# K loads of causal attention in 1 KB pieces, paced by the scores, with six q and three K slots, later maximum splits and later transposes

## The chip, the cores and the metric

The kernel runs on one core of a Trainium2 chip. The metric is the device time of one execution in microseconds (us). Three executions of the kernel before took 1096.3 to 1099.21 us, with a median of 1096.45 us.

## What is computed

Two transformer layers on a sequence of 1024 tokens with 512 channels, in float32. Layer 0 is causal attention with 32 heads of 16 channels (with rotary embedding and a small adapter of 10 extra keys), followed by a layer norm, a gated lookup block and a second norm. Layer 1 is causal attention with 32 query heads and 8 key heads, a norm, a SwiGLU block and the last norm. What the change touches is the attention core:

```python
# layer 0; layer 1 is alike, with each of 8 key heads shared by 4 query heads
scores = jnp.einsum('bhqd,bhkd->bhqk', q, k) / jnp.sqrt(jnp.asarray(hd, x.dtype))
scores = jnp.where(causal, scores, jnp.asarray(-jnp.inf, x.dtype))
attn = jax.nn.softmax(scores, axis=-1)
y = jnp.einsum('bhqk,bhkd->bhqd', attn, v)
```

## The kernel before, in words

Attention runs once per layer in `attention()`. Heads are worked in 8 groups of 4 (`NG`, `R`); the sequence is cut in two chunks of 512 queries (`CH`). A **unit** is one group and one chunk, so there are 16 units per layer; a unit of chunk 0 has 4 tiles of 128 keys, one of chunk 1 has 8. Each unit goes through two passes over its scores.

**First pass (maxima).** `entry()` on PE multiplies q and k (line 845), adds the causal mask (line 850), and DVE reduces each result to row maxima (line 985). A float32 product is made of bf16 parts: each number is split in three, and six products of parts are stacked along 96 partitions. So q and k stand in SBUF in stacked form, and K's part 0 is needed in three copies, part 1 in two, part 2 in one: `load_k` (line 712) writes 3, 2 and 1 copies in three DMAs. In layer 0 a group of K is 768 KB, in layer 1 192 KB.

**The maxima's way back.** POOL splits a unit's maxima into three bf16 parts (`split_max`, lines 1008 to 1014), PE transposes them (entry `"T"`, line 833), DVE copies the result to `mT` (line 976), and ACT issues a DMA of 12 KB, called the **mT DMA** here (`load_max`, line 942), which writes three more rows under the q parts. With three rows of -1 under K (a memset on POOL, line 1017), the second product gives scores minus their maximum.

**Second pass.** `scores()` on PE (line 870) multiplies q and k again with these rows, ACT takes the exponential (line 930), POOL masks the diagonal tiles with `affine_select` (line 1035), and `values()` (line 888) multiplies by V. The exponentials of a unit are numbered b, 8 of them in chunk 0 and 16 in chunk 1. The first `scores` of a unit waits for its mT DMA (`max_loaded`).

**What sets the order.** The order is computed in Python. PE runs maxima ahead of the scores by `LEAD`: one group and 2500 columns. The `"T"` of unit u stands in the list of unit u+1 at index `TURN_AT`. On ACT, `load_max(u+1)` stands behind the exponential b = 4 of unit u. On POOL, the split of a unit is put as soon as PE will have issued that unit's maxima, among the `affine_select`s of the unit in progress; POOL runs in order, so an `affine_select` behind a split waits for it. On SP (the queue that issues the q and K loads) there are 4 slots each for q and K (`NS`). Three loads stand ahead of the attention block (`load_first`, issued while the adapter still runs, or in the projections of layer 1), the rest of the 4 slots are filled at its start, x follows in one DMA of 2 MB, and then each unit that ends frees a q slot and every second one a K slot:

```python
for u in range(NU):
    if u + NS < NU:
        sp.wait_ge(scores_ready, first_exp[u + 1])
        stacked.load_q(sp, u + NS)
    g, c = divmod(u, CH)
    if c == 1 and g + NS < NG:
        stacked.load_k(sp, g + NS)
```

## Time and profile before

| what | value |
|---|---|
| median of three executions | 1096.45 us (1096.3 to 1099.21) |
| the profiled execution | 1095.61 us, span of its instructions 1093.8 us |
| PE busy | 935.5 us (86%) |
| DVE busy | 672.5 us (61%) |
| ACT busy | 483.1 us (44%) |
| POOL busy | 281.3 us (26%) |
| mean granted TensorE clock | 0.91 |

The layers follow each other: attention of layer 0 fills about 139 to 470 us of the span, attention of layer 1 about 637 to 910 us. An engine's busy share is a mean over all stages; a wait counts only where it stands on the engine that the stage is bound by. PE clock 1.00 is 2.4 GHz, 0.50 is 1.2 GHz.

### The profile page before, as it was taken

How to read it: one execution, taken by the hardware profiler on the slowest of the kernel's cores; microseconds unless marked ns; L12 is line 12 of the kernel's file. 1: busy time of each engine (PE TensorE's matmuls, PEld its weight loads, DVE VectorE, ACT ScalarE, POOL GpSimd, SP SyncE). 2: the span in 40 equal slices, each digit the busy share in tenths (PEclk: the TensorE clock that was granted, in tenths of full speed). 3: DMA queues.
4: the chain of work that ended last, by engine and by line, in shares of the span. 5: the costliest groups of instructions: out<-in, count | busy, mean ns of one | idle time of the engine just before them, and what ended most of it. 6: DMA issues, size and time to landing. Idle time of an engine off the chain costs nothing. (4 is left out here: it accounts for less than half of the span.)

```text
span 1093.8 us, 14661 instructions
## 1 busy us (share of the span) xinstructions
PE 935.5 (86%) x5334; PEld 503.8 (46%) x5334; DVE 672.5 (61%) x1177; ACT 483.1 (44%) x750; POOL 281.3 (26%) x529
## 2 busy tenths in 40 slices
PE   6889948976966999888968869999999988799998
PEld 4557822322322333266536523333333325677766
DVE  5975336645645677168474776777777724835464
ACT  4221401543543566622262214655666663346730
POOL 2554051212212222201524521222222223012300
PEclk9997965889889999899888967999999989999999
DMA  9221144112012000020002330110110001052001
GB/s 312 85 90 59 28 100 128 30 40 59 24 37 58 16 18 15 2 97 1 0 1 70 114 89 16 39 37 24 37 31 17 17 1 39 1 180 78 20 21 58
DMA packets 42233, 57.10 MB, mean 52 GB/s; under 512 B 7280, under 2 KB 30384, under 8 KB 41392
## 3 DMA queue, kind: packets, MB, share of 16 engines
q1 hardware_dynamic: 40528, 55.74, 17.2%
q8 instruction: 45, 0.74, 0.3%
q10 hardware_dynamic: 1632, 0.39, 0.2%
q14 instruction: 28, 0.23, 0.1%
HBM read 43.41 MB, written 12.32 MB: 51 GB/s over the span
## 5 line engine op out<-in xcount | busy, mean ns | idle before, releaser
L985 DVE TENSOR_REDUCE mx<-psum 128x1 f32<-128x512 f32 (+3 forms) x640 | 374.2, 632 | 193.6 <-PE psum L850 137.8
L930 ACT ACTIVATE arena_p<-psum 128x1024 f32<-128x1024 f32 x192 | 173.8, 953 | 190.3 <-PE psum L870 189.0
L845 PE MATMUL psum<-arena_s 96*128 96x512 bf16 (+3 forms) x768 | 235.4, 358 | 21.1 <-DMA arena_s<-k_parts 13.3
L870 PE MATMUL psum<-arena_s 99*128 99x512 bf16 (+3 forms) x768 | 200.8, 347 | 56.1 <-DMA arena_s<-mT 33.0
L930 ACT ACTIVATE arena_x<-psum 128x512 f32<-128x512 f32 (+1 forms) x192 | 121.6, 677 | 96.1 <-PE psum L870 96.0
L845 PEld LDWEIGHTS psum<-arena_s 96*128 96x128 bf16 x768 | 70.2, 101 | 145.3 <-DVE mx L985 76.0
L870 PEld LDWEIGHTS psum<-arena_s 99*128 99x128 bf16 x768 | 58.2, 101 | 146.9 <-ACT arena_p L930 44.2
L1035 POOL TENSOR_SCALAR_AFFINE_SELECT arena_p<-arena_p 128x256 f32<-128x256 f32 x128 | 50.7, 406 | 229.6 <-ACT arena_p L930 229.6
L259 PE MATMUL psum<-x_h,w 128*128 128x512 f32 x224 | 88.8, 460 | 11.5 <-DVE w L476 8.4
L850 PE MATMUL psum<-maskb,ident_b 128*128 128x128 bf16 (+1 forms) x384 | 98.2, 256 | 0.0
L888 PE MATMUL psum<-arena_p,v_grp 128*32 128x512 f32 (+1 forms) x768 | 91.1, 594 | 0.0
L888 PE MATMUL psum<-arena_x,v_grp 128*32 128x256 f32 (+2 forms) x768 | 64.0, 437 | 13.7 <-POOL arena_x L1035 13.7
L259 PEld LDWEIGHTS psum<-x_h,w 128*128 128x128 f32 x224 | 45.4, 203 | 28.5 <-DVE w L476 10.0
L1035 POOL TENSOR_SCALAR_AFFINE_SELECT arena_x<-arena_x 128x256 f32<-128x256 f32 x128 | 50.6, 406 | 22.8 <-ACT arena_x L930 20.2
L1008 POOL CAST mst<-mx 128x16 bf16<-128x16 f32 x32 | 6.3, 196 | 193.8 <-DVE mx L960 100.4
L434 ACT CAST arena_p<-arena_o 128x512 bf16<-128x512 f32 x26 | 16.1, 619 | 86.6 <-DMA q_parts<-arena_p 41.9
L1586 PE MATMUL psum<-x_h,ff_w 128*128 128x512 f32 (+1 forms) x176 | 45.6, 403 | 1.7 <-ACT ff_flags L1643 0.9
L259 PE MATMUL psum<-x_l,w 128*128 128x512 f32 x112 | 46.6, 416 | 0.0
L1123 PE MATMUL psum<-wo_h,yT 128*128 128x512 f32 x128 | 43.8, 403 | 1.6 <-DVE arena_s L1196 1.6
L468 DVE CAST arena_p<-arena_o 128x512 bf16<-128x512 f32 x26 | 32.3, 1241 | 20.8 <-POOL arena_o L542 20.7
L1586 PE MATMUL psum<-x_l,ff_w 128*128 128x512 f32 (+1 forms) x176 | 45.0, 398 | 0.0
L542 POOL TENSOR_TENSOR arena_o<-arena_o,arena_p 128x512 f32<-128x512 f32 x26 | 32.8, 1263 | 44.6 <-ACT arena_p L434 44.6
(202 smaller groups left out, 1238.7 us busy)
## 6 DMA issues: line engine op xcount, KB each, us to landing
q_parts<-arena_p SPq DMA_DIRECT2D x48, 128.0 KB
arena_s<-q_parts SPq DMA_DIRECT2D x32, 192.0 KB, 2.9
ff_raw<-in_w_in SPq DMA_DIRECT2D x11, 512.0 KB, 3.5
arena_s<-q_parts SPq DMA_DIRECT2D x32, 128.0 KB, 3.0
k_parts<-arena_p SPq DMA_DIRECT2D x30, 128.0 KB
arena_w<-in_w SPq DMA_DIRECT2D x12, 256.0 KB, 6.4
arena_s<-k_parts SPq DMA_DIRECT2D x8, 384.0 KB
ff_wd_raw<-in_w_down SPq DMA_DIRECT2D x1, 2560.0 KB, 11.4
```

Source lines behind the costliest of these rows:

```text
L259: last = pe.matmul(out, lhs[i](k), rhs[j](k), start=k + n == 0, stop=k == KC - 1 and n == 2)
L468: dve.tensor_copy(parts[:, n % 2, 1, :], t_cos[:, n % 2, :]).then_inc(mid_ready, 1)
L542: pool.tensor_tensor(t_cos[:, s, :], rotated(n), parts[:, s, 0, :], ALU.subtract)\
L845: last = pe.matmul(psum[:, bank, width * n:width * n + width], q_st[0:KS, b % NS, 512 * r + P * i:512 * r + P * i + P], k_st[0:KS, g % NS, ...
L850: last = pe.matmul(psum[:, bank, 0:width * n].rearrange("p (h k) -> p h k", h=n) [:, :, width - P:width], ident_b[:, :], maskb[:, :].rearr ...
L870: last = pe.matmul(psum[:, 2 * (n % 2) + t, o:512], k_st[0:KM, g % NS, at:at + P], q_st[0:KM, u % NS, 512 * r + o:512 * r + 512], start=Tr ...
L888: last = pe.matmul(psum[32 * r:32 * r + VW, 6, o:512], v_grp[:, u // CH % 2, kt, r if layer == 0 else 0, :], pr[(n + r // 2) % NP_RING][:, ...
L930: act.activation(pr[n % NP_RING][:, :, o:512], psum[:, 2 * (n % 2):2 * (n % 2) + 2, o:512], ACT.Exp, scale=scale).then_inc(exp_ready, 1)
L985: dve.tensor_reduce(mx[:, b % 2, kc, col:col + 4 * len(heads) - 3:4], src, AX, ALU.max)\
L1035: pool.affine_select(out=tri, in_=tri, compare_op=ALU.is_ge, fill=0.0, base=0, pattern=[[0, 2], [1, P]], channel_multiplier=-1).then_inc(m ...
L1123: last = pe.matmul(psum[:, 5, :], yT_hl[i][:, t % 2, k, :], w_out[j][:, k, :], start=k + n == 0, stop=k == KC - 1 and n == 2)
L1586: last = pe.matmul(psum[0:rows[i], 2 * (n % 3) + u, :], ff.w_hl[a][:, i % 2, col:col + rows[i]], x_hl[b][:, k, 512 * c:512 * c + 512], sta ...
```

## The change

It has five parts. (1) `load_k` loads one chunk of 512 keys of one copy per DMA: in layer 0 twelve DMAs of 64 KB per group, each of 64 rows of 1 KB, written as 16 partitions x 4 heads x 512; in layer 1 six DMAs per group (3, 2 and 1 copies for each chunk). PE waits for K per chunk. (2) Six q slots and three K slots. (3) SP paces the loads: the K of group g+3 goes out in the first unit of group g+1, in portions that wait for 0, 2, 4 and 6 scores of that unit; q loads follow at 9 and 17 scores; x comes in eight DMAs of 256 KB in group 6. (4) POOL's split of a unit is due three entries later. (5) The transpose `"T"` stands at index 6 of a chunk 0 list and 8 of a chunk 1 list, 4 before. Three K slots instead of four also take one memset away.

```diff
-NS = 4
+NS, NK = 6, 3
...
-        self.k_loaded = [ph.sem(f"k_loaded{s}") for s in range(NS)]
+        self.k_loaded = [[ph.sem(f"k_loaded{s}{c}") for c in range(CH)] for s in range(NK)]
+        self.k_count = 96 if layer == 0 else 48
...
-    def load_k(self, sp, g):
-
-        for kp, (j0, n) in enumerate(((0, 3), (3, 2), (5, 1))):
-            sp.dma_start(
-                self.k[D * j0:D * (j0 + n), g % NS, :],
-                self.k_parts[kp, :, self.kr * g:self.kr * g + self.kr, :]
-                .rearrange("(o d) h t -> o d (h t)", o=1).broadcast_to([n, D, self.kr * T]))\
-                .then_inc(self.k_loaded[g % NS], 16)
+    def load_k(self, sp, g, c, copies=range(6)):
+
+        cs = slice(512 * c, 512 * c + 512)
+        dst = self.k[:, g % NK, :].rearrange("p (h t) -> p h t", t=T)
+        for kp, rows in enumerate(((0, 1, 2), (3, 4), (5,))):
+            heads = self.k_parts[kp, :, self.kr * g:self.kr * g + self.kr, cs]
+            if self.kr == 1:
+                if 0 not in copies:
+                    return
+                n = len(rows)
+                sp.dma_start(dst[D * rows[0]:D * (rows[0] + n), 0, cs],
+                             heads.rearrange("d h t -> h d t").broadcast_to([n, D, 512]))\
+                    .then_inc(self.k_loaded[g % NK][c], 16)
+                continue
+            for j in rows:
+                if j in copies:
+                    sp.dma_start(dst[D * j:D * j + D, :, cs], heads).then_inc(self.k_loaded[g % NK][c], 16)
...
         self.load_q(sp, 0)
-        self.load_k(sp, 0)
+        self.load_k(sp, 0, 0)
         self.load_q(sp, 1)
+        self.load_k(sp, 0, 1)
...
-    TURN_AT = 4
+    TURN_AT = (6, 8)
...
-            out.insert(min(TURN_AT, len(out)), "T")
+            out.insert(TURN_AT[steps[b][0]] if b < NU else 0, "T")
...
-            for g in range(2, NS):
-                stacked.load_k(sp, g)
-            if x_load:
-                sp.dma_start(x_load[0], x_load[1]).then_inc(x_load[2], 16)
-            for u in range(NU):
-                if u + NS < NU:
-                    sp.wait_ge(scores_ready, first_exp[u + 1])
-                    stacked.load_q(sp, u + NS)
-                g, c = divmod(u, CH)
-                if c == 1 and g + NS < NG:
-                    stacked.load_k(sp, g + NS)
+            stacked.load_q(sp, 4)
+            for g in range(-1, NG - 1):
+                base = first_exp[CH * g + CH]
+                for c in range(CH):
+                    for n in range(2 if g + NK < NG else 0):
+                        if g >= 0 or c + n:
+                            sp.wait_ge(scores_ready, base + 4 * c + 2 * n)
+                        stacked.load_k(sp, g + NK, c, range(3 * n, 3 * n + 3))
+                for u, at in ((CH * g + 1 + NS, 9), (CH * g + CH + NS, 17)):
+                    if u < NU:
+                        sp.wait_ge(scores_ready, base + at)
+                        stacked.load_q(sp, u)
+                if x_load and g == NG - 3:
+                    for t in range(NT):
+                        sp.wait_ge(scores_ready, base + 2 * t + 2)
+                        sp.dma_start(x_load[0][:, t, :], x_load[1][:, t, :]).then_inc(x_load[2], 16)
...
-                    if c == 0:
-                        pe.wait_ge(k_loaded[g % NS], 48 * (g // NS + 1))
+                    pe.wait_ge(k_loaded[g % NK][c], stacked.k_count * (g // NK + 1))
...
-            for s in range(NS):
+            for s in range(NK):
                 pool.memset(k_st[KS:KM, s, :], -1.0).then_inc(rows, 1)
...
-                    while split < NU and first_entry[split + 1] <= issued_by(u, max(0, 2 * b - 4)):
+                    while split < NU and min(first_entry[split + 1] + 3, first_entry[NU]) \
+                            <= issued_by(u, max(0, 2 * b - 4)):
                         split_max(split)
```

The order on SP, one group of layer 0 (line 704 or, after, 705 loads q; 712 or 726 loads K). Before:

```order
L704 DMA arena_s<-q_parts 48x4x512 [waits att0_scores_ready]
L704 DMA arena_s<-q_parts 32x4x512
L704 DMA arena_s<-q_parts 16x4x512
L712 DMA arena_s<-k_parts 48x1x4096
L712 DMA arena_s<-k_parts 32x1x4096
L712 DMA arena_s<-k_parts 16x4096
```

With the change:

```order
L726 DMA arena_s<-k_parts 16x4x512 [waits att0_scores_ready]
L726 DMA arena_s<-k_parts 16x4x512 x2
L726 DMA arena_s<-k_parts 16x4x512 [waits att0_scores_ready]
L726 DMA arena_s<-k_parts 16x4x512 x2
L726 DMA arena_s<-k_parts 16x4x512 [waits att0_scores_ready]
L726 DMA arena_s<-k_parts 16x4x512 x2
L726 DMA arena_s<-k_parts 16x4x512 [waits att0_scores_ready]
L726 DMA arena_s<-k_parts 16x4x512 x2
L705 DMA arena_s<-q_parts 48x4x512 [waits att0_scores_ready]
```

Three K loads without a wait of their own became four portions of three, each behind a wait, and they now stand ahead of the q load.

The order on POOL in a chunk 0 unit of layer 0 (lines 1008 to 1014, after 1024 to 1030, are a split; 1035, after 1052, masks). Before:

```order
L1035 AFFINE_SELECT arena_x<-arena_x 128x2x128 [waits att0_exp_ready] x3
L1008 CAST mst<-mx 128x16 [waits att0_qk_ready,att0_max_joined]
L1010 TENSOR_TENSOR md<-mx,mst 128x16 [waits att0_max_high]
L1012 CAST mst<-md 128x16 [waits att0_max_rest]
L1014 TENSOR_TENSOR mst<-md,mst 128x16 [waits att0_max_mid]
L1035 AFFINE_SELECT arena_x<-arena_x 128x2x128 [waits att0_exp_ready]
L1035 AFFINE_SELECT arena_p<-arena_p 128x2x128 [waits att0_exp_ready] x4
```

With the change:

```order
L1052 AFFINE_SELECT arena_x<-arena_x 128x2x128 [waits att0_exp_ready] x4
L1024 CAST mst<-mx 128x16 [waits att0_qk_ready,att0_max_joined]
L1026 TENSOR_TENSOR md<-mx,mst 128x16 [waits att0_max_high]
L1028 CAST mst<-md 128x16 [waits att0_max_rest]
L1030 TENSOR_TENSOR mst<-md,mst 128x16 [waits att0_max_mid]
L1052 AFFINE_SELECT arena_p<-arena_p 128x2x128 [waits att0_exp_ready] x4
```

The last mask of a unit, which stood behind the split, now stands ahead of it. Only at the last split of a layer does one mask still stand behind it.

The order on PE where a chunk 1 unit is worked (line 833, after 850, is the transpose; 845 and 861 maxima, 870 and 886 scores, 888 and 904 values). Before:

```order
L870 MATMUL psum<-arena_s_54 128x512 x2
L845 MATMUL psum<-arena_s_54 128x512
L833 MATMUL psum<-ident_b_61,mst0 48x128
L845 MATMUL psum<-arena_s_54 128x128 x2
L850 MATMUL psum<-maskb_62,ident_b_61 128x256
L870 MATMUL psum<-arena_s_54 128x512 x2
L845 MATMUL psum<-arena_s_54 128x128 x2
```

With the change:

```order
L886 MATMUL psum<-arena_s_54 128x512 x2
L861 MATMUL psum<-arena_s_54 128x128 x2
L866 MATMUL psum<-maskb_62,ident_b_61 128x256
L886 MATMUL psum<-arena_s_54 128x512 x2
L861 MATMUL psum<-arena_s_54 128x512 x2
L850 MATMUL psum<-ident_b_61,mst0 48x128
L886 MATMUL psum<-arena_s_54 128x512 x2
```

The transpose went behind four more maxima (two of 128x256 columns, two of 512) and behind two more pairs of scores. In a chunk 0 unit it went behind two more.

## Rows read from the trace of the kernel before

**Rows 1.** Who waited for whom, whole span: total us, times, longest us.
```profile
PE psum L870 <- DMA arena_s<-mT: 33.0, 5, 8.0
PE psum L888 <- POOL arena_x L1035: 13.7, 16, 1.6
PE psum L845 <- DMA arena_s<-k_parts: 13.3, 1, 13.3
```
**Rows 2.** Sums by stretch: us, PE, PEld, DVE, ACT, POOL busy; clock, DMA share, GB/s.
```profile
188.12:214.13 26.01, 21.71 (x138) 8.01 (x137) 15.32 (x27) 13.61 (x17) 4.54 (x13) 0.87 0.11 30
214.13:377.86 163.73, 126.97 (x873) 49.56 (x872) 94.80 (x173) 76.74 (x104) 33.52 (x100) 0.87 0.15 40
377.86:408.94 31.08, 29.00 (x219) 11.59 (x218) 23.65 (x44) 18.97 (x26) 8.38 (x25) 1.00 0.11 27
...
672.87:692.96 20.09, 19.39 (x138) 7.33 (x137) 15.28 (x27) 13.39 (x17) 4.22 (x13) 1.00 0.09 22
...
724.04:755.13 31.09, 29.00 (x219) 11.59 (x218) 23.66 (x44) 18.97 (x26) 8.06 (x25) 1.00 0.12 34
```
**Rows 3.** Timeline of SP: the q load that marks a group's start; start us, us.
```profile
214.13 1.26 SPq L704 DMA_DIRECT2D arena_s<-q_parts  x3
```
**Rows 4.** Timelines of ACT and PE around one stall of layer 0.
```profile
261.37 0.73 ACTq L942 DMA_DIRECT2D arena_s<-mT  x1
...
265.16 0.22 PE L850 MATMUL psum<-maskb,ident_b 128*128 128x128 bf16 x1
272.90 1.03 PE L870 MATMUL psum<-arena_s 99*128 99x512 bf16 x2 [7.53 <-DMA arena_s<-mT]
```
**Rows 5.** Sums by stretch during K and q loads, columns as in rows 2.
```profile
219.00:225.00 6.00, 5.58 (x51) 2.55 (x52) 4.05 (x8) 2.56 (x5) 2.65 (x7) 1.00 0.20 64
226.00:228.00 2.00, 0.00 (x0) 0.00 (x0) 0.09 (x1) 0.00 (x0) 0.00 (x0) 0.95 0.82 203
726.50:730.00 3.50, 2.48 (x28) 1.06 (x28) 2.00 (x6) 1.18 (x2) 2.26 (x8) 1.00 0.28 77
```
**Rows 6.** The page's DMA issues: KB each, median us from issue to landing (q loads).
```profile
arena_s<-q_parts SPq DMA_DIRECT2D x32, 64.0 KB, 3.0
```
**Rows 7.** Timelines of SP, PE and POOL at the start of layer 0's attention.
```profile
130.79 1.31 SPq L704 DMA_DIRECT2D arena_s<-q_parts  x3
...
152.26 0.37 PE L845 MATMUL psum<-arena_s 96*128 96x128 bf16 x2 [13.33 <-DMA arena_s<-k_parts]
...
139.82 10.41 POOL L1017 MEMSET arena_s<- 3x4096 bf16 x3 [33.94 <-POOLq L244]
...
159.60 0.20 POOL L1008 CAST mst<-mx 128x16 bf16<-128x16 f32 x1 [5.24 <-DVE mx L985]
```
**Rows 8.** Timelines of POOL and PE at the start of layer 1's attention.
```profile
637.18 2.73 POOL L1017 MEMSET arena_s<- 3x1024 bf16 x3 [3.74 <-POOLq L244]
...
637.37 0.37 PE L845 MATMUL psum<-arena_s 96*128 96x128 bf16 x2 [2.72 <-PEq L244]
```
**Rows 9.** Timelines of POOL and PE at a split in layer 1.
```profile
727.50 0.20 POOL L1008 CAST mst<-mx 128x16 bf16<-128x16 f32 x1 [5.00 <-DVE mx L960]
...
728.51 0.41 POOL L1035 TENSOR_SCALAR_AFFINE_SELECT arena_x<-arena_x 128x256 f32<-128x256 f32 x1
...
728.97 0.42 PE L888 MATMUL psum<-arena_x,v_grp 128*32 128x128 f32 x8 [0.82 <-POOL arena_x L1035]
```
**Rows 10.** Timelines of ACT and PE, mT DMA and next scores in layer 1.
```profile
731.27 0.73 ACTq L942 DMA_DIRECT2D arena_s<-mT  x1
...
735.12 0.59 PE L870 MATMUL psum<-arena_s 99*128 99x512 bf16 x2
```
**Rows 11.** Timelines of PE and ACT at a chunk 1 transpose, and the page's DVE group.
```profile
739.36 0.24 PE L833 MATMUL psum<-ident_b,mst 128*48 128x128 bf16 x1
...
745.21 1.02 ACT L930 ACTIVATE arena_x<-psum 128x1024 f32<-128x1024 f32 x1 [1.69 <-PE psum L870]
...
L985 DVE TENSOR_REDUCE mx<-psum 128x1 f32<-128x512 f32 (+3 forms) x640 | 374.2, 632 | 193.6 <-PE psum L850 137.8
```

More of the change, by code:

```diff
@@ L689, in __init__ @@
         self.kr = R if layer == 0 else 1
-        self.q = view(arena_s, 0, [NS, R * 512], BF16)
-        self.k = view(arena_s, 16384, [NS, self.kr * T], BF16)
+        self.k = view(arena_s, 0, [NK, self.kr * T], BF16)
+        self.q = view(arena_s, 24576 if layer == 0 else 8192, [NS, R * 512], BF16)
         self.q_loaded = [ph.sem(f"q_loaded{s}") for s in range(NS)]
-        self.k_loaded = [ph.sem(f"k_loaded{s}") for s in range(NS)]
+        self.k_loaded = [[ph.sem(f"k_loaded{s}{c}") for c in range(CH)] for s in range(NK)]
+        self.k_count = 96 if layer == 0 else 48
     def wait_stored(self, engine):
@@ L808, in _ @@
             stacked.load_q(sp, 2)
-            stacked.load_k(sp, 1)
+            for c in range(CH):
+                stacked.load_k(sp, 1, c)
             stacked.load_q(sp, 3)
-            for g in range(2, NS):
-                stacked.load_k(sp, g)
-            if x_load:
-                sp.dma_start(x_load[0], x_load[1]).then_inc(x_load[2], 16)
-            for u in range(NU):
-                if u + NS < NU:
-                    sp.wait_ge(scores_ready, first_exp[u + 1])
-                    stacked.load_q(sp, u + NS)
-                g, c = divmod(u, CH)
-                if c == 1 and g + NS < NG:
-                    stacked.load_k(sp, g + NS)
+            stacked.load_q(sp, 4)
+            for g in range(-1, NG - 1):
+                base = first_exp[CH * g + CH]
+                for c in range(CH):
+                    for n in range(2 if g + NK < NG else 0):
[10 more added lines that the diff above has]
+                        sp.dma_start(x_load[0][:, t, :], x_load[1][:, t, :]).then_inc(x_load[2], 16)
         @block.tensor
@@ L846, in entry @@
                                      q_st[0:KS, b % NS, 512 * r + P * i:512 * r + P * i + P],
-                                     k_st[0:KS, g % NS, at:at + width], start=n == 0, stop=kc < c)
+                                     k_st[0:KS, g % NK, at:at + width], start=n == 0, stop=kc < c)
                 if kc == c:
@@ L863, in scores @@
                     if u == 0:
-                        pe.wait_ge(rows, NS)
+                        pe.wait_ge(rows, NK)
                 if n >= 2:
@@ L869, in scores @@
                     at = T * key_head(r) + P * kt
-                    last = pe.matmul(psum[:, 2 * (n % 2) + t, o:512], k_st[0:KM, g % NS, at:at + P],
+                    last = pe.matmul(psum[:, 2 * (n % 2) + t, o:512], k_st[0:KM, g % NK, at:at + P],
                                      q_st[0:KM, u % NS, 512 * r + o:512 * r + 512], start=True, stop=True)
@@ L1014, in split_max @@
                 pool.tensor_tensor(low, md[:, :], mid, ALU.subtract).then_inc(max_ready, 1)
-            for s in range(NS):
+            for s in range(NK):
                 pool.memset(k_st[KS:KM, s, :], -1.0).then_inc(rows, 1)
-            pool.wait_ge(rows, NS)
+            pool.wait_ge(rows, NK)
             load_v(0)
@@ L1194, in _ @@
                     if layer == 0 and t == 0:
-                        dve.wait_ge(x_loaded, 16)
+                        dve.wait_ge(x_loaded, 16 * NT)
                     dve.tensor_tensor(h[:, t % 2, :], psum[:, 5, :], x_tok[:, t, :], ALU.add).then_inc(z_added, 1)
```

## The prediction

> **What bounds the kernel now.** I read the list of waits first, then sums by stretch, then timelines at the places that they name. In the waits [rows 1] the reader is to see that PE, the busiest engine, lost 33.0 us in five waits for the mT DMA, 13.3 us in one wait for K, and 13.7 us in 16 waits for POOL's masks. The sums by stretch [rows 2] have their edges where SP issues the q load that a finished unit sets free; [rows 3] is one such edge. The last group of layer 0 that has no K load beside it, 377.86 to 408.94, takes 31.08 us, just what a group of layer 1 takes (31.09). The four groups before it, each with a K load, take 163.73 us together, 40.9 each. In both kinds the other engines do the same work per group; the quick groups have PE busy 29.00 of 31.08 us at clock 1.00, so PE bounds them. The slow ones have a mean clock of 0.87: each has a stall and after it a stretch at 1.2 GHz.
>
> The stall itself is in [rows 4]: ACT issues the mT DMA at 261.37, PE has done all else at 265.38 and starts the scores only at 272.90, 11.5 us after a DMA of 12 KB was issued. [Rows 5] say what the DMA engines did in the same place of the group before: in six microseconds beside the K load only 0.20 of the 16 engines were busy, that is three, at 64 GB/s; while q loads ran, 0.82 of them, at 203 GB/s. So K's 8 KB rows crowd on about three engines, and mT waits among them. In layer 1 the K load is a quarter as long (0.28 busy for 3.5 us) and is over before mT is issued [rows 5, 10].
>
> **The change part by part.** The profiled execution took 1095.61 us, 0.84 below the median of 1096.45, and the sum is made against it.
>
> *K at the start.* PE's first maxima of layer 0 wait 13.33 us for all of K's first group [rows 7]. Now they wait for q and for six DMAs of 64 KB, issued right behind q's first three. Three q issues take SP 1.31 us [rows 7], 0.44 each, so the nine end at 130.79 + 9 x 0.44 = 134.8, and a q load of the same size and shape lands 3.0 us after its issue [rows 6]: 137.8. That is before the block begins, which POOL's first instruction puts at 139.82 [rows 7]; SP's 18 issues end at 138.7, also before it. In layer 1 PE began 0.19 us after POOL [rows 8], so PE can begin at 140.0 and gains 152.26 - 140.0 = 12.3 us. POOL holds some of it: three memsets take 10.41 us [rows 7], so it is free at 150.2, while the first unit's maxima, which took 159.60 - 152.26 = 7.3 us, end at 147.3. The split comes up to 3 us late, its transpose stands four maxima later (4 x 374.2/640 = 2.3 us of DVE, [rows 11]), and I take off 0.5: **-11.8 us**, bounds -8 (K lands 4 us later than q did) and -12.3.
>
> *The second unit of layer 0.* It took 26.01 us, its counterpart in layer 1 20.09 [rows 2], with one of the five stalls in it. With K and the 2 MB of x out of the way: **-5.9 us**.
>
> *The four groups.* 163.73 - 4 x 31.08 = **-39.4 us** [rows 2]. This includes the half clock after each stall, which goes with it. The DMAs that take the place of the three K loads are twelve per group; SP needs 12 x 0.44 = 5.2 us of a 31 us group for them, and SP has nothing else but three-DMA q loads. K is late for nobody: the portions wait for 0, 2, 4 and 6 of a group's 24 scores, some 7 us into it, and PE's maxima of group g+3 begin 2500 of 18432 columns before the end of group g+1, some 27 us into it. Even at the old pace of 768 KB at 64 GB/s, 12 us, K would be there. The q loads at 9 and 17 scores and x in group 6 have a group and more of room.
>
> Here a rule speaks against the change. A 64 KB q load lands in 3.0 us [rows 6] and q moves at 203 GB/s [rows 5], while the 768 KB K load in large rows moves at 64: in this trace the smaller pieces are the quicker ones. The Trainium skill, page "DMA: Bandwidth & Descriptors", section "Rules for kernel authors", advises to coalesce small transfers into one large one, since under 64 KB one pays mostly overhead; by that rule K would get slower and this term would be nothing, 1070 us in all instead of 1031.
>
> *POOL's split behind the mask.* POOL waits 5.00 us for DVE in a split, the mask behind it starts at 728.51 though its input was ready before, and PE idles 0.82 us for it [rows 9]. Such a gap of 0.82 is there in twelve groups, six per layer, and one of 1.6 in the last group of each layer; they are 13.0 of the 13.7 us in [rows 1]. With the mask ahead of the split the twelve go: **-9.8 us**. In the last group one mask still stands behind the split, so I leave the 1.6s. Bounds: -8 (an ACT wait is next in line) and -13 (the last two go too).
>
> *The later transpose.* In chunk 1 it comes four maxima, 2.3 us of DVE, later: from 739.36 to about 741.7, and ACT, which has the mT DMA behind exponential b = 4, would wait for it until about 742.3. ACT's next exponentials then end about 0.7 us late, and ACT idles 1.69 us after them, before 745.21 [rows 11]. Cover: that idle time; cost **0**, and 0.7 x 14 = 10 us if it were gone.
>
> *mT among the new pieces.* The mT DMA of a chunk 0 unit is issued after exponential 4, and portions of K go out at 4 and 6 scores (in layer 1 the second chunk at 4), so they now meet. In layer 1 PE takes the scores 735.12 - 731.27 = 3.85 us after the issue and without idling [rows 10]; with 3.0 us to land, 0.85 is to spare, and the transpose two maxima later takes up to 1.2 of that: I take 0.5, which leaves 0.35. From above: if mT waits out two portions of 192 KB at 203 GB/s, 1.9 us, six groups of layer 0 lose 1.55 each; if it waits out 96 KB at 77 GB/s, 1.25 us, six of layer 1 lose 0.9 each: 15 us. From below: nothing. A gain is excluded, since a DMA can't land sooner for company. I take **+2 us**, near the lower end, because 203 GB/s leaves free time on every engine between portions.
>
> Sum: -11.8 - 5.9 - 39.4 - 9.8 + 2 = -64.9; 1095.61 - 64.9 = 1030.7, forecast **1031 us**.
>
> **The rivals.**
> *A. mT is still held, by less.* The upper bound above: 1031 - 2 + 15 = 1044 us, decided by whether mT lands over 0.35 us later than alone. For it: portions and mT are now issued within 2 us of each other; before, K's issue ended 4 us ahead of mT's [rows 3, 4]. Against: short pieces. Layer 1's K still names its 3 or 2 copies as outermost dimension, and the 12 KB of mT are written as 3 x 16 rows. A rule of the same page makes this worse (section "Why a DMA increments its semaphore by 16 and not by 1"): a DMA uses as many engines as divide both slowest dimensions, the lowest numbered first, which would put mT and K's copies on the same three; the 0.20 and 0.28 of [rows 5] agree with three. Chance 0.14.
> *B. ACT waits behind the transpose* and the cover is not there: 1031 + 10 = 1041 us. For it: ACT has load_max in the middle of its stream. Against: 1.69 us of idle time. Chance 0.05.
> *C. The pieces don't spread.* If the 64 KB pieces also sit on three engines, a portion of 192 KB at 64 GB/s takes 3 us and two hold mT 6 us: six groups of layer 0 lose 5.65 less the 2 us already counted, 1031 + 32 = 1063. For it: a piece writes only 16 partitions. Against: the third q load of every unit has the same shape and lands in 3.0 us [rows 6]. Chance 0.04.
> *D. Slower than before.* mT is held in both layers as long as it was by 8 KB rows: layer 0 keeps its 45.3 us, and six groups of layer 1 get the 40.9 - 31.1 = 9.8 us that four groups of layer 0 had: 1095.6 + 59 - 11.8 - 9.8 = 1133 us. It decides where mT comes more than about 6 us late in each of the twelve groups with K. For it: mT and K meet closer than before. Against: layer 1's whole K passed in 3.5 us [rows 5]. Chance 0.03.
> *E. Nothing changes*, because the five waits were not K's doing: no end within 3 us of 1096 without some other loss as large as the gains at the start. Against: the group without a K load has no stall [rows 2]. Chance 0.02.
>
> **How the numbers follow.** Forecast 0.72, A 0.14, B 0.05, C 0.04, D 0.03, E 0.02. A measurement of this kernel tells 0.3%, 3.3 us, from no change. Faster: 0.72 + 0.14 + 0.05 + 0.04 = 0.95; within 0.3%: 0.02; slower: 0.03. Low end: start -0.5, POOL -3.2, mT -2 and 3 us of the remaining 1.3 us per group in which PE idles: 1022. High end: rival A and the start at its worst, 1044 + 3.8 = 1048. This leaves out C, D and E, 0.09, and the far tails.
>
> **What would show it.** No wait of PE for mT over 1 us, and K's wait at the start gone or under 2 us; first maxima of layer 0 at 140 to 142 us of the span; groups of both layers at about 30.3 us, all at clock 1.00 between starts; waits of PE for masks down to some 4 us in total; DMA share above 0.2 but short while K loads. Wrong would be: groups of layer 0 at 32 us and more with waits for mT (A or C), groups of layer 1 above 31.1 (A, B or D), ACT idle before an mT issue longer than PE's slack (B).

## The result and the profile after

| what | before | after |
|---|---|---|
| median of four executions each | 1097.83 us (1096.3 to 1101.05) | 1028.47 us (1025.11 to 1030.47) |
| the profiled execution, its span | 1095.61, 1093.8 us | 1025.11, 1023.4 us |
| PE busy | 935.5 us (86%) | 922.8 us (90%) |
| mean granted clock | 0.91 | 0.93 |

The ratio is 0.936, with an interval of 0.933 to 0.940: faster by 69.4 us in the medians, 70.5 in the profiled executions. In the changed kernel's list of waits, the columns as in [rows 1], these are the longest that are left on PE in the attention, beside 4.5 us in two waits where its blocks begin:

```profile
PE psum L886 <- ACT arena_p L946: 10.9, 40, 0.7
PE psum L886 <- ACT arena_x L946: 6.5, 20, 0.8
PE psum L904 <- POOL arena_x L1052: 3.9, 4, 1.6
```

The 33.0 us for mT and the 13.3 us for K of [rows 1] have no successor here. The masks' 13.7 us in 16 waits are 3.9 in four. A K piece now lands 2.2 us after its issue, by the page's DMA issues (KB each, median us):

```profile
arena_s<-k_parts SPq DMA_DIRECT2D x96, 64.0 KB, 2.2
```

To see where the 70 us come from, both traces are cut where a group's first exponential starts: group 0, groups 1 to 4, 5 and 6, and the last group of layer 0, then group 0, groups 1 to 6 and the last group of layer 1. First the kernel before, then the changed one; columns as in [rows 2].

```profile
179.57:215.12 35.55, 30.90 (x182) 11.11 (x181) 18.71 (x32) 19.02 (x25) 7.38 (x20) 0.80 0.11 35
215.12:378.85 163.73, 126.97 (x873) 49.56 (x872) 94.80 (x173) 76.74 (x105) 33.52 (x100) 0.87 0.15 40
378.85:441.01 62.16, 57.99 (x437) 23.18 (x436) 47.31 (x87) 37.95 (x52) 16.77 (x50) 1.00 0.08 21
441.01:469.53 28.52, 22.58 (x155) 6.14 (x153) 2.38 (x6) 18.91 (x26) 7.07 (x20) 0.88 0.00 1
664.38:693.95 29.57, 28.51 (x182) 10.42 (x181) 18.67 (x32) 18.79 (x25) 7.07 (x20) 0.88 0.06 16
693.95:880.45 186.50, 173.99 (x1309) 69.52 (x1308) 141.96 (x259) 113.82 (x156) 48.38 (x150) 1.00 0.12 29
880.45:909.91 29.46, 23.07 (x155) 6.05 (x153) 2.37 (x6) 18.95 (x26) 7.06 (x20) 0.88 0.00 1
```

```profile
167.76:197.00 29.24, 27.41 (x182) 10.42 (x181) 18.57 (x32) 18.57 (x26) 7.87 (x21) 0.94 0.18 49
197.00:316.05 119.05, 115.43 (x873) 47.42 (x872) 93.81 (x173) 76.22 (x104) 34.05 (x100) 1.00 0.21 55
316.05:375.59 59.54, 57.73 (x437) 23.70 (x436) 46.91 (x87) 38.11 (x53) 16.62 (x49) 1.00 0.21 57
375.59:405.82 30.23, 24.27 (x155) 6.25 (x153) 2.37 (x6) 18.90 (x26) 7.10 (x20) 0.83 0.00 1
600.49:630.33 29.84, 28.89 (x182) 10.69 (x181) 18.57 (x32) 18.79 (x25) 7.55 (x21) 0.87 0.12 32
630.33:809.08 178.75, 173.28 (x1309) 71.10 (x1308) 140.75 (x259) 114.35 (x157) 48.76 (x149) 1.00 0.10 27
809.08:839.32 30.24, 24.28 (x155) 6.25 (x153) 2.37 (x6) 18.91 (x26) 7.10 (x20) 0.83 0.00 1
```

Row by row: -6.3, -44.7, -2.6, **+1.7**, +0.3, -7.75, **+0.8**. The four groups of layer 0 that had stalls now run at clock 1.00 and take 119.05/4 = 29.76 us each, as the groups of layer 1 do (178.75/6 = 29.79); before, the groups without a stall took 31.08. Only the last groups got clearly longer, at a mean clock of 0.83 in place of 0.88; whether the change did this is taken up below. The start of layer 0 is left, on SP, PE and POOL of the changed kernel:

```profile
129.81 1.31 SPq L705 DMA_DIRECT2D arena_s<-q_parts  x3
...
136.38 2.78 SPq L726 DMA_DIRECT2D arena_s<-k_parts  x6
...
139.75 0.27 PE L861 MATMUL psum<-arena_s 96*128 96x128 bf16 x2 [1.78 <-PEq L244]
...
139.56 10.41 POOL L1033 MEMSET arena_s<- 3x4096 bf16 x3 [34.69 <-POOLq L244]
...
151.79 0.27 PE L850 MATMUL psum<-ident_b,mst 128*48 128x128 bf16 x1 [1.86 <-POOL mst L1030]
```

From the first q issue to PE's first maxima it takes 139.75 - 129.81 = 9.9 us and no longer 152.26 - 130.79 = 21.5 [rows 7]. PE then waits 1.86 us at the first transpose for POOL, and the first exponential comes 167.76 - 129.81 = 37.95 us after the first issue instead of 48.78: -10.8. With -1.0 ahead of the first issue and nothing between and behind the layers (-0.2, +0.2) the rows add up to the -70.4 us of the span.

### The profile page after: what moved, and what is told of

Same layout as the page of the kernel before. It is cut to its first block and busy times, and to the rows that moved or that the text cites. A ratio compares the mean times of both kernels' runs of the same rounds, so it can differ in the third digit from the quotient of the medians.

```text
span 1023.4 us, 14774 instructions
## 1 busy us (share of the span) xinstructions
PE 922.8 (90%) x5334; PEld 503.9 (49%) x5334; DVE 669.7 (65%) x1177; ACT 482.9 (47%) x750; POOL 278.9 (27%) x527
## 5 line engine op out<-in xcount | busy, mean ns | idle before, releaser
L861 PE MATMUL psum<-arena_s 96*128 96x512 bf16 (+3 forms) x768 | 227.7, 354 | 7.8 <-PEq L244 4.5
L886 PE MATMUL psum<-arena_s 99*128 99x512 bf16 (+3 forms) x768 | 193.4, 336 | 19.9 <-ACT arena_p L946 10.9
L886 PEld LDWEIGHTS psum<-arena_s 99*128 99x128 bf16 x768 | 55.0, 99 | 106.8 <-ACT arena_p L946 44.8
L904 PE MATMUL psum<-arena_x,v_grp 128*32 128x256 f32 (+2 forms) x768 | 59.2, 422 | 3.9 <-POOL arena_x L1052 3.9
L259 PEld LDWEIGHTS psum<-x_h,w 128*128 128x128 f32 x224 | 46.1, 206 | 28.5 <-DVE w L476 9.7
L904 PEld LDWEIGHTS psum<-arena_p,v_grp 128*32 128x32 f32 x768 | 21.0, 114 | 47.3 <-issue 39.0
```

The costliest lines, as they stand in the source:

```text
L259: last = pe.matmul(out, lhs[i](k), rhs[j](k), start=k + n == 0, stop=k == KC - 1 and n == 2)
L861: last = pe.matmul(psum[:, bank, width * n:width * n + width], q_st[0:KS, b % NS, 512 * r + P * i:512 * r + P * i + P], k_st[0:KS, g % NK, ...
L886: last = pe.matmul(psum[:, 2 * (n % 2) + t, o:512], k_st[0:KM, g % NK, at:at + P], q_st[0:KM, u % NS, 512 * r + o:512 * r + 512], start=Tr ...
L904: last = pe.matmul(psum[32 * r:32 * r + VW, 6, o:512], v_grp[:, u // CH % 2, kt, r if layer == 0 else 0, :], pr[(n + r // 2) % NP_RING][:, ...
```

## The experiments

All ratios are to the kernel before, run on the same chip. The first issue of layer 0 lies at 129 to 136 us of the span in these profiles, though the code ahead of it is the same; so starts are counted from that issue or from the begin of the attention's block, and single parts are read from the length of groups.

**Spread at the old pace.** The kernel before; layer 0's K in 64 KB pieces, all twelve of a group issued at the old time (here and below PE's count on K's semaphore follows the number of DMAs).

```diff
+        if self.kr == R:
+            dst = self.k[:, g % NS, :].rearrange("p (h t) -> p h t", t=T)
+            for c in range(CH):
+                cs = slice(512 * c, 512 * c + 512)
+                for kp, copies in enumerate(((0, 1, 2), (3, 4), (5,))):
+                    for j in copies:
+                        sp.dma_start(dst[D * j:D * j + D, :, cs],
+                                     self.k_parts[kp, :, self.kr * g:self.kr * g + self.kr, cs])\
+                            .then_inc(self.k_loaded[g % NS], 16)
+            return
```

> The kernel before, with one thing changed: layer 0's K is loaded copy by copy in twelve DMAs of 64 KB, 1 KB rows, in place of three of 768 KB together with 8 KB rows. Slots, times of issue, x, POOL's splits and the transposes stay as before. Theory (K's rows sat on three DMA engines and mT waited among them; spread over all engines they pass before mT is issued): the five waits for mT go, groups 2 to 5 of layer 0 take 31.1 us like the group without a K load (-39.4), the second unit of layer 0 takes 20 to 23 us (-3 to -6), PE's first maxima of layer 0 come at 140 to 142 us of the span (-10 to -12): 1038 to 1046 us. Rival (it was the pace: a whole K at once is too much beside mT in whatever form): K at the start gains, but the groups with a K load stay above 35 us: 1065 to 1085 us.

Measured: 1047.19 us, ratio 0.954 [0.951, 0.958]. PE's list has no wait for mT. Groups 1 to 4, and four microseconds beside the K load:

```profile
202.30:326.67 124.37, 116.01 (x873) 46.34 (x872) 94.57 (x173) 75.91 (x105) 33.68 (x100) 1.00 0.20 53
265.00:269.00 4.00, 2.98 (x32) 1.28 (x31) 2.81 (x7) 2.12 (x3) 1.83 (x7) 1.00 0.70 170
```

163.73 - 124.37 = 39.4 us, the forecast term to the decimal. The loads now fill 0.70 of the engines where it was 0.20 [rows 5]. The pace was not needed for this.

**8 KB rows, but the 16 rows outermost.** The kernel before; only the shape of the DMA differs.

```diff
+        if self.kr == R:
+            for kp, copies in enumerate(((0, 1, 2), (3, 4), (5,))):
+                for j in copies:
+                    sp.dma_start(self.k[D * j:D * j + D, g % NS, :],
+                                 self.k_parts[kp, :, self.kr * g:self.kr * g + self.kr, :]
+                                 .rearrange("d h t -> d (h t)")).then_inc(self.k_loaded[g % NS], 16)
+            return
```

> The kernel before, with one thing changed: layer 0's K is loaded copy by copy, six DMAs of 16 rows of 8 KB each, so that the outermost dimension is the 16 rows and not the 3 or 2 copies. The packets are not cut into 1 KB. Theory (it is the number of engines): nearly all of the gain of the run with 1 KB pieces at the old pace, 1038 to 1050 us, with waits for mT under 3 us each because a long row ahead of mT on each of 16 engines costs less than a microsecond. Rival (it is the length of the rows): mT still waits as in [rows 1], groups near 40 us, 1075 to 1096 us.

Measured: 1050.21 us, ratio 0.955 [0.951, 0.959], the same as with 1 KB rows. Groups 1 to 4, and five microseconds of K load:

```profile
207.69:332.01 124.32, 115.98 (x873) 46.33 (x872) 94.55 (x173) 75.89 (x105) 33.53 (x100) 1.00 0.26 53
240.50:245.50 5.00, 3.98 (x38) 1.92 (x37) 3.49 (x10) 2.22 (x5) 2.67 (x9) 1.00 0.94 143
```

So the length of the rows was not the harm: with 8 KB rows on nearly all engines (0.94) PE has no wait for mT in the list, and only 1.4 us for K at the start. The Trainium skill, page "DMA: Bandwidth & Descriptors", section "Rules for kernel authors", says that a leading broadcast of c copies confines a DMA to at most c engines. These runs agree: with the copies outermost 0.20 of the 16 engines were busy, some three [rows 5], without them 0.70 and 0.94.

**Few engines, 2 KB rows.** The kernel before; K in twelve DMAs a group, copies still outermost.

```diff
+        if self.kr == R:
+            dst = self.k[:, g % NS, :].rearrange("p (h t) -> p h t", t=T)
+            for r in range(R):
+                for kp, (j0, n) in enumerate(((0, 3), (3, 2), (5, 1))):
+                    sp.dma_start(dst[D * j0:D * (j0 + n), r, :],
+                                 self.k_parts[kp, :, R * g + r:R * g + r + 1, :]
+                                 .rearrange("d h t -> h d t").broadcast_to([n, D, T]))\
+                        .then_inc(self.k_loaded[g % NS], 16)
+            return
```

> The kernel before with layer 0's K cut into twelve DMAs a group, one head of 3, 2 or 1 copies each, rows of 2 KB, copies still outermost, at the old time. Few engines as before, but shorter rows; SP needs some 7 us for the issues, the three engines some 12 us for the bytes. Theory (few engines, and bytes queued ahead of mT): waits for mT of 3 to 8 us stay, groups of 35 to 41 us, 1065 to 1100 us. Rival (length of the rows: mT's packets take turns with K's, and a 2 KB turn is short): waits under 1 us, groups of 31 to 32 us, 1050 to 1062 us.

Measured: 1071.55 us, ratio 0.974 [0.966, 0.981]. The waits stay, shorter; groups 1 to 4 lose 140.75 - 124.37 = 16.4 us to them and to the clock behind them:

```profile
PE psum L879 <- DMA arena_s<-mT: 13.4, 5, 2.8
```
```profile
215.61:356.36 140.75, 122.34 (x873) 48.27 (x872) 94.73 (x173) 76.55 (x104) 33.67 (x100) 0.95 0.17 47
254.00:262.00 8.00, 5.96 (x54) 2.58 (x52) 4.97 (x10) 2.94 (x6) 3.37 (x10) 1.00 0.23 77
```

The longest wait is 2.8 us, under the 3 to 8 that was written down. Two things changed with the row length: there are twelve issues in place of three, and they take SP 7.6 us, in one group from 251.21 to 258.84, so that a part of K isn't issued yet when mT is, at 257.14. Which of them shortened the waits isn't shown; on 0.23 of the engines the two together don't cure it.

**The old K load, later.** The kernel before; the three large DMAs go out 16 scores into the next group, behind that unit's mT.

```diff
-                if c == 1 and g + NS < NG:
+                if layer == 1 and c == 1 and g + NS < NG:
                     stacked.load_k(sp, g + NS)
+                if layer == 0 and c == 0 and 1 <= g and g - 1 + NS < NG:
+                    sp.wait_ge(scores_ready, first_exp[u + 1] + 8)
+                    stacked.load_k(sp, g - 1 + NS)
```

> The kernel before with layer 0's K in the same three large DMAs with 8 KB rows, but issued 16 scores into the next group, behind the issue of that unit's mT, so that some 17 us pass before the next mT. Theory (mT waited because K's rows were queued on its engines when it was issued; form and size are harmless when they don't meet): the four waits of groups 2 to 5 go, those groups take 31.1 us; the start stays (first maxima 152) and the second unit of layer 0 stays at 26 us: 1056 to 1060 us. Rival (8 KB rows on few engines do harm wherever they run, as to q): groups above 33 us, 1068 us or above.

Measured: 1058.55 us, ratio 0.962 [0.954, 0.969]; groups 1 to 4:

```profile
213.96:338.34 124.38, 116.02 (x873) 46.33 (x872) 94.61 (x173) 75.91 (x105) 33.66 (x100) 1.00 0.19 51
```

In these groups the slow load does no harm, since it doesn't meet an mT. The start, which this edit leaves alone, keeps its waits: 12.9 us for K and one of 3.3 us for mT in the second unit. The stall needed both: few engines, and K queued shortly ahead.

**Few engines at the new pace.** The changed kernel, pieces of one head with the copies outermost.

```diff
-            for j in rows:
-                if j in copies:
-                    sp.dma_start(dst[D * j:D * j + D, :, cs], heads).then_inc(self.k_loaded[g % NK][c], 16)
+            if rows[0] in copies:
+                n = len(rows)
+                for r in range(R):
+                    sp.dma_start(dst[D * rows[0]:D * (rows[0] + n), r, cs],
+                                 heads[:, r:r + 1, :].rearrange("d h t -> h d t").broadcast_to([n, D, 512]))\
+                        .then_inc(self.k_loaded[g % NK][c], 16)
```

> The changed kernel, with layer 0's K in the same 1 KB rows, the same slots and the same pace, but each DMA takes one head of 3, 2 or 1 copies with the copies as outermost dimension (12 DMAs a chunk). Theory (it is the number of engines): the pieces sit on three engines, at 64 GB/s a portion of 192 KB takes 3 us and more; waits of PE for mT come back, groups of layer 0 with a K load take 33 to 40 us, the first maxima come 4 to 8 us later; 1045 to 1085 us. Rival (it is the length of the rows, and the pace): no waits for mT, groups of 29.8 us as in the changed kernel, 1028 to 1033 us (the start perhaps 2 us later for SP's issues).

Measured: 1035.95 us, ratio 0.943 [0.940, 0.946]. A miss for the theory as written: no waits for mT, and groups 1 to 4 of 119.26/4 = 29.8 us. SP's row and POOL's first tell why, and where most of the loss arose:

```profile
211.99:331.25 119.26, 115.61 (x873) 47.34 (x872) 93.78 (x173) 76.22 (x105) 33.89 (x100) 1.00 0.20 55
```
```profile
153.27 10.41 POOL L1036 MEMSET arena_s<- 3x4096 bf16 x3 [47.81 <-POOLq L244]
...
210.99 16.16 SPq L727 DMA_DIRECT2D arena_s<-k_parts  x24
```

The 24 issues of a group take SP 16.2 us, 768 KB in 16.2 us is 49 GB/s, less than the 64 that three engines moved [rows 5], so not much can be queued. At the start the 24 issues stand ahead of the attention's block, which begins 153.27 - 135.28 (the first q issue here) = 18.0 us after the first issue and not 9.75. Whether 1 KB rows on few engines would hold mT if issued at once wasn't tried.

**POOL's splits and the transposes: both back, then each alone.** The changed kernel with the old lines in place of the new:

```diff
-                    while split < NU and min(first_entry[split + 1] + 3, first_entry[NU]) \
-                            <= issued_by(u, max(0, 2 * b - 4)):
+                    while split < NU and first_entry[split + 1] <= issued_by(u, max(0, 2 * b - 4)):
...
-            out.insert(TURN_AT[steps[b][0]] if b < NU else 0, "T")
+            out.insert(min(TURN_AT, len(out)), "T")
```

The last pair, with TURN_AT = 4, puts the transposes back, the first pair the splits. Both back:

> The changed kernel with POOL's splits and PE's transposes at the places of before (parts 4 and 5 undone); K in pieces, the pace and the slots stay. Theory (these two parts alone made the groups without stall shorter by 1.3 us, more than the 0.82 of the prediction): groups 1 to 6 of both layers take 31.0 to 31.1 us again, the last groups are 1 to 2 us shorter, 1040 to 1045 us. By the prediction's term: +9.8, 1038 us, groups of 30.6. Rival (the slots and the pace of the loads did a part): groups stay below 30.5 us, 1030 to 1036 us.

Only the transposes back (the new splits alone):

> The changed kernel with the transposes at their old place (four entries into the next unit) and POOL's splits at the new one. Theory (the later split alone removes the 0.82 us gap, the rest of the 1.32 us comes from the later transpose): groups 1 to 6 of both layers take 30.1 to 30.4 us; the split now ends behind the place of the old transpose, so PE and DVE may wait for POOL's mst there instead. If the split did it all: 29.8 us, the time of the changed kernel, 1028 us. If the transposes must move with the splits: PE waits for mst in every unit, groups of 31 us and more, 1040 us or above.

Only the splits back (the new transposes alone):

> The changed kernel with POOL's splits at their old place (ahead of the mask) and the transposes at the new one, 6 or 8 entries into the next unit. Theory (the 0.82 us gap is the split's alone): the gap at the mask stays, groups of 30.6 to 31.1 us, 1037 to 1043 us. Rival (the later transpose is what counts): groups of 29.8 to 30.2 us, 1028 to 1033 us.

Measured: 1043.45 us, ratio 0.950 [0.947, 0.952], with both back; 1032.47, 0.938 [0.930, 0.947], with the new splits alone; 1032.99, 0.939 [0.932, 0.946], with the new transposes alone. The stretches are groups 1 to 4, in this order with both back, with the new splits alone and with the new transposes alone:

```profile
204.63:328.95 124.32, 115.97 (x873) 46.34 (x872) 94.56 (x173) 75.89 (x104) 33.54 (x100) 1.00 0.20 53
```
```profile
200.16:320.28 120.12, 115.05 (x873) 47.17 (x872) 94.61 (x173) 75.90 (x105) 34.03 (x100) 1.00 0.21 55
```
```profile
197.81:321.08 123.27, 116.36 (x873) 46.62 (x872) 93.82 (x173) 76.22 (x104) 33.54 (x100) 1.00 0.20 53
```

A quarter of each is one group, and the parts add up: 31.08 with both back, -1.05 for the splits (30.03), -0.26 for the transposes (30.82), -1.32 for both (29.76). With the later transposes twelve waits of PE's scores for ACT go, one a group, 5.6 us in the list; with both back, then with the transposes alone:

```profile
PE psum L886 <- ACT arena_x L946: 12.1, 32, 0.8
```
```profile
PE psum L886 <- ACT arena_x L946: 6.5, 20, 0.8
```

The slots and the pace of the loads changed these groups by nothing: 124.32 us here, 124.37 in the first run.

**A better order on POOL.** In the changed kernel the last group of a layer still has the mask behind a split, and stretches of it run at half clock. PE's rows there, and the sums of two of its stretches:

```profile
379.32 0.50 PE L904 MATMUL psum<-arena_x,v_grp 128*32 128x128 f32 x8 [1.58 <-POOL arena_x L1052]
...
382.77 3.22 PE L904 MATMUL psum<-arena_p,v_grp 128*32 128x512 f32 x16
...
392.94 3.45 PE L904 MATMUL psum<-arena_p,v_grp 128*32 128x512 f32 x16
```
```profile
379.91:384.23 4.32, 3.82 (x17) 0.91 (x19) 0.22 (x1) 2.66 (x5) 2.04 (x6) 0.50 0.01 3
392.86:397.18 4.32, 4.32 (x21) 0.92 (x20) 0.00 (x0) 1.42 (x3) 0.00 (x0) 0.60 0.00 0
```

PE idles 1.58 us, then values of 16 matmuls take 3.22 us at 1.2 GHz, and later the clock falls again. The first edit moves three things: the first transpose, the first split, and, by the last line, the split of a layer's last unit:

```diff
-            out.insert(TURN_AT[steps[b][0]] if b < NU else 0, "T")
+            out.insert((TURN_AT[steps[b][0]] if b > 1 else 4) if b < NU else 0, "T")
...
             for s in range(NK):
+                if s == NK - 1:
+                    pool.wait_ge(rows, s)
+                    split_max(0)
+                    pool.wait_ge(max_ready, 1)
                 pool.memset(k_st[KS:KM, s, :], -1.0).then_inc(rows, 1)
...
-            split = 0
+            split = 1
...
-                    while split < NU and min(first_entry[split + 1] + 3, first_entry[NU]) \
+                    while split < NU and (split < NU - 1 or u >= NU - 2) and min(first_entry[split + 1] + 3, first_entry[NU]) \
```

> The changed kernel with three places in POOL's order: the split of the last unit comes behind the last mask of the unit before, so that this mask waits for no split; the first split of a layer comes ahead of the last memset and of the first copy of V; its transpose stands 4 and not 8 entries into the second unit. Theory (the first transpose waited 1.86 us for POOL, PE idled 1.58 us in each last group, and that idle time is what brings the clock down to 1.2 GHz there): start 1.5 to 2.5 us shorter, last groups 28.5 us and not 30.24: 1022 to 1026 us. Rival (the clock falls in the last groups whatever POOL does, and DVE, not the transpose, sets the start): 1026 to 1029 us.

Measured: 1018.12 us, ratio 0.925 [0.923, 0.928]. More than expected at the ends. At the start the first exponential comes 171.40 - 134.08 = 37.3 us after the first issue, against 37.95, but here the attention's block, which POOL's first memset opens, begins late itself, 10.4 us after that issue and not 9.75:

```profile
144.44 6.96 POOL L1037 MEMSET arena_s<- 3x4096 bf16 x2 [40.19 <-POOLq L244]
```

Counted from there it is 171.40 - 144.44 = 27.0 us, in the changed kernel 167.76 - 139.56 = 28.2: the start did gain, 1.2 us where 1.5 to 2.5 were expected. Then the last line alone was run, with the rest as in the changed kernel:

> The changed kernel with one condition changed: the split of a layer's last unit comes only behind the last mask of the unit before. Theory (the whole gain of the run with three places in POOL's order is this one: the last groups took 24.6 us there and not 30.24, and the start gained nothing): last groups 24.6 us in both layers, start as in the changed kernel, 1016 to 1019 us. Rival (the first split and transpose gave a part): 1020 us or more, or last groups above 26 us.

Measured: **1016.54 us**, ratio 0.924 [0.922, 0.927]: about 12 us under the changed kernel for one condition. The last groups of both layers, and the values that took 3.22 us:

```profile
376.45:401.06 24.61, 19.64 (x155) 5.85 (x153) 2.37 (x6) 18.93 (x26) 6.62 (x19) 1.00 0.00 1
806.06:830.66 24.60, 19.64 (x155) 5.86 (x153) 2.37 (x6) 18.93 (x26) 6.62 (x19) 1.00 0.00 1
```
```profile
381.36 1.71 PE L904 MATMUL psum<-arena_p,v_grp 128*32 128x512 f32 x16
```

The start is the changed kernel's again, 28.2 us from the block's begin to the first exponential; what the first edit gains there doesn't show in the medians. The wait of 1.58 us is gone, in its place PE waits 0.67 us for POOL at the last transpose, and PE stays at 2.4 GHz: 5.6 us a layer here. But where the wait stands, the last group takes anything from 28.5 to 30.3 us in these profiles, whatever else is done to the kernel. The first line is layer 0's last group in the run with few engines at the new pace, the second in the run with the old K load later, whose splits and transposes are the old ones:

```profile
390.78:419.30 28.52, 22.61 (x155) 6.15 (x153) 2.37 (x6) 18.91 (x26) 7.07 (x20) 0.88 0.00 1
400.52:430.76 30.24, 24.33 (x155) 6.25 (x153) 2.38 (x6) 18.91 (x26) 7.09 (x20) 0.83 0.00 1
```

So the condition is worth 3.9 to 5.6 us a layer, and it isn't shown that the change made layer 0's last group 1.7 us longer. This version beats both kernels.

**Two more on top of the first edit.** Scores of a layer's first unit ahead of the second unit's maxima:

```diff
-        return sum(1 for n in reached if n <= done + LEAD)
+        lead = LEAD
+        if u == 0:
+            first = unit_columns[0] + 3500
+            lead = first + (LEAD - first) * min(slot, 5) // 5
+        return sum(1 for n in reached if n <= done + lead)
...
+            if layer == 1:
+                stacked.wait_stored(act)
             load_max(0)
```

> The same, and PE issues the scores of each layer's first unit some six entries after the end of its own maxima and not behind all maxima of the second unit; the rest of these is spread over the first five slots (in layer 1 ACT waits for the stores of q and K first). Theory (at a layer's start DVE is the bound for about 15 us while PE and ACT wait, and five exponentials fit beside it): 3 to 5 us less per layer than without it, 1014 to 1020 us. Rival (PE stands in the exponentials' waits and DVE goes idle by as much): within 2 us of the run without it.

Measured: 1020.78 us, ratio 0.930 [0.927, 0.933]; nothing gained. The first exponential comes 13.6 us sooner after the first issue, 12.3 sooner from the block's begin, but the stretch from there to group 1 takes 44.69 us with PE busy throughout at a mean clock of 0.75, and not 29.69 at 0.87:

```profile
153.29:197.98 44.69, 43.57 (x232) 15.55 (x231) 33.69 (x61) 18.67 (x25) 8.61 (x25) 0.75 0.12 32
```
```profile
171.40:201.09 29.69, 28.74 (x182) 10.64 (x181) 18.57 (x32) 18.79 (x26) 7.87 (x21) 0.87 0.18 48
```

And matmuls that nobody reads in the last unit:

```diff
+                if u == NU - 1 and n > first_exp[u]:
+                    if n == first_exp[u] + 1:
+                        pe.wait_ge(qk_taken, first_entry[NU + 1])
+                    pe.matmul(psum[:, RING[first_entry[NU + 1] % len(RING)], 0:512],
+                              q_st[0:KS, u % NS, 0:P], k_st[0:KS, g % NK, 0:512], start=True, stop=True)
                 if n >= 2:
                     pe.wait_ge(exp_ready, n - 1)
```

> The changed kernel with the same three places in POOL's order, and one matmul of 512 columns that nobody reads ahead of each of the last unit's scores but the first, 15 per layer, which adds 15 x 0.22 = 3.3 us of PE at full clock. Theory (in the last unit PE idles 0.6 to 0.8 us per exponential for ACT, and the clock falls for it): PE stays at 2.4 GHz in the last unit, its chunk 1 unit takes 17 us or less and not 18.95, 1 to 4 us less than without the filler. Rival (the filler only lengthens PE's chain): 0 to 5 us more than without it.

Measured: 1019.85 us, ratio 0.926 [0.923, 0.929]. The chunk 1 unit with the filler, then without it:

```profile
384.91:403.09 18.18, 16.52 (x117) 5.14 (x116) 0.00 (x0) 13.23 (x17) 3.22 (x8) 1.00 0.00 1
```
```profile
386.97:404.27 17.30, 13.64 (x102) 3.70 (x102) 0.00 (x0) 13.22 (x17) 3.22 (x8) 1.00 0.00 1
```

The clock was at 1.00 without it once the 1.58 us were gone, so the filler only adds 0.9 us a layer, as the rival had it.

## Why the prediction was right

The forecast was 1031 us, the median 1028.47; against the profiled execution the sum said -64.9 and -70.5 came. By its steps:

- *What bounds the kernel.* Right, and shown: K crowded on few engines, mT waited behind it. Spreading alone (first two runs) ends the stall, and moving the load alone ends it in the four groups; shorter rows alone don't.
- *K at the start*, -11.8: right in size, though other parts of the change had a share in it that the term does not name. From the first issue PE's first maxima came 11.5 us sooner and the first exponential 10.8; from the block's begin the first exponential came 11.55 sooner, 28.20 us in place of 179.57 - 139.82 = 39.75. In the first run that stretch takes 171.70 - 137.79 = 33.91 us, with splits and transposes both back 174.71 - 144.27 = 30.44; these are POOL's memsets there, and PE's wait at the first transpose with both back:

```profile
137.79 13.86 POOL L1027 MEMSET arena_s<- 3x4096 bf16 x4 [33.99 <-POOLq L244]
...
144.27 10.41 POOL L1033 MEMSET arena_s<- 3x4096 bf16 x3 [38.17 <-POOLq L244]
```
```profile
PE psum L850 <- POOL mst L1030: 4.0, 1, 4.0
```

  So K's pieces gave 5.8 us, slots and pace 3.5, the size of the memset that three K slots save, and the later transpose 2.2: at its new place PE waits 1.86 us for POOL and not 4.0, and with the new transposes alone the stretch takes 168.55 - 140.36 = 28.19. The prediction took 0.5 off for that order.
- *The second unit of layer 0*, -5.9: all of group 0 gained 6.3.
- *The four groups*, -39.4: 39.4 by the first run. The rule of the Trainium skill to coalesce (page "DMA: Bandwidth & Descriptors", section "Rules for kernel authors"), by which 1070 us would have come, did not hold here: at the same total of bytes the kernel with 64 KB pieces is faster by 50 us. The size did not decide it, for 128 KB per DMA (second run) does as well; the outermost dimension did.
- *POOL's split behind the mask*, -9.8: mis-sized. It is 12 x 1.05 = 12.6 us; the sum counted only the 0.82 us that [rows 9] show as idle time, and missed 0.23 us a group, by which PE's busy time fell (115.97/4 = 28.99 with both back, 115.05/4 = 28.76 with the new splits).
- *The later transpose*, 0: a gain that the sum left out. Its cover held: in the changed kernel ACT waits 1.8 us behind the transpose 14 times, in idle time of about the same length that it had before, 1.69 us [rows 11], and the groups got no longer for it. But only ACT's loss was looked at, and not what PE's scores might gain, 12 x 0.26 = 3.1 us, and 2.2 more at layer 0's start.

```profile
ACT arena_x L946 <- DVE mx L1001: 25.1, 14, 1.8
```
- *mT among the new pieces*, +2: nothing. PE has no wait for it in the list, so rivals A and C fell; D and E fell with the total, and B with the gain of the later transposes. One reading under A was loose: 0.20 of 16 engines are about three, 0.28 are 4.5.
- *Not in the sum*: the last groups, +2.5 us together. The two 1.58 us waits stayed, as the prediction had it. How long the clock stays down around them it did not price. That differs between runs with the same wait, as the two lines above show, so these +2.5 us may well be chance; why it differs is open. The last condition above removes the two waits, and 11 us go with them.

Net: start +1.0, second unit -0.4, splits and transposes -5.9, mT -2.0, last groups +2.5, and -0.7 in small pieces make the 5.5 us by which the sum was short. The forecast lies as near as it does in part because the misses have both signs. The signs that the text named came: no wait for mT, masks at 3.9 us, clock 1.00 between the starts and the last groups. The first maxima came at 139.75, just ahead of the 140 to 142 that was named, and groups took 29.8 us and not 30.3.

## What to carry to other kernels

When a small transfer on the critical path lands late, look at the DMA share beside it: a low share while a large load runs, as the 0.20 here, points to a load on few engines. Put its many rows outermost, or issue it where no small transfer follows. An idle microsecond on PE is to be priced with the granted clock of the stretch behind it, and an engine's order of two short operations can be worth more than a load's pace.

## What was not expected of the hardware

- 1.58 us of idle PE, in a group with few other matmuls, stood ahead of stretches at 0.50 and 0.60 of the clock; with 0.67 us in its place the group had a mean clock of 1.00 and was 3.9 to 5.6 us shorter.
- With 1 KB rows 0.70 of the engines moved 170 GB/s, with 8 KB rows 0.94 of them moved 143, 15 and 9.5 GB/s for a busy engine. The length of the rows does not explain it: 8 KB rows on the three engines of [rows 5] moved 64 / 3.2 = 20. The cause is open; neither form held mT.
- SP's issues are not free: twelve took 5.8 us in the first run and 24 took 16.2 us, and with the 24 ahead of it the attention's block began 18.0 us after the first issue and not 9.75.
